# Early weight loads and splits, and the idle products at the entries, in a four-layer transformer kernel

### What does this kernel compute?

```python
x = x + 0.5 * L0_ffn(norm(x)); x = x + L0_attn(norm(x)); x = x + 0.5 * L0_ffn(norm(x))   # token-shift feed-forward
x = x + 0.5 * L1_ffn(norm(x)); x = x + L1_attn(norm(x)); x = x + 0.5 * L1_ffn(norm(x))   # GeLU mixture, rotary attention
x = x + 0.5 * L2_ffn(norm(x)); x = x + L2_attn(norm(x)); x = x + 0.5 * L2_ffn(norm(x))   # routed mixture, linear attention
x = x + 0.5 * L3_ffn(norm(x)); x = x + L3_attn(norm(x)); x = x + 0.5 * L3_ffn(norm(x))   # SwiGLU mixture, distance attention

def L1_ffn(x):   # 8 experts, top 2, computed densely
    g = softmax(x @ gate_w + gate_b); v, i = top_k(g, 2)
    h = gelu(x @ w1[e] + b1[e]); h = gelu(h @ w2[e] + b2[e]); out[e] = h @ w3[e] + b3[e]
    return sum(v * out[i])

def L2_ffn(x):   # 64 experts in 8 groups, top 4 groups, top 8 experts, and a shared one
    s = sigmoid(x @ router_w.T); w = normalized scores of the chosen 8
    return shared(x) + sum(w[e] * (silu(x @ gate[e]) * (x @ up[e])) @ down[e])

def L1_attn(x):  # 16 heads of 64
    q, k = rope(x @ wq.T + bq, x @ wk.T + bk); v = x @ wv.T + bv
    return softmax(causal(q @ k.T) / 8) @ v @ wo.T + bo
```

### What was edited?

Rotary attention, the routed mixture and the SwiGLU mixture are laid out anew in the arena, so that first weights lie where the stage before has nothing. Rotary's tables and weights are asked for without a wait, right behind the loads of the mixture before it. The second mixture of a layer asks for its first weights (3 of 8 for GeLU, 7 of 34 for the routed one, 4 of 9 for SwiGLU) once the attention's variance is out, and splits the first ones ahead of the tokens. The first mixture of a layer asks as soon as its layer begins, splits one high part ahead of the tokens, and has 10 idle products in place of 20. Four idle products are added behind the last work of a layer. Of the two copies of the transposed tokens the high one now comes first in two mixtures. The diff, cut:

```diff
@@ MixFfn.pe
         last.then_inc(s.v_ready, 1)
+        m.keep_busy(eng, m.bank[6], LEAVING * self.call)      # LEAVING = 4, ENTERING = 10
@@ GeluMoe
+    FIRST = 3
...
-        self.turn = Turn(m, self.norm, [(m.xt[:, :], None, None), (self.xh, None, None)])
+        self.turn = Turn(m, self.norm, [(self.xh, None, None), (m.xt[:, :], None, None)])
     def sync(self, eng):
-        eng.wait_ge(m.ln_var, self.norm.n + 1)
+        if self.call:
+            eng.wait_ge(m.ln_var, self.norm.n)
         for e in range(self.SLOTS):
+            if e == self.FIRST and self.call:
+                eng.wait_ge(m.ln_var, self.norm.n + 1)
             eng.dma_start(self.ring[e], m.ins["l1_w"][e]).then_inc(self.loads[e], 16)
     def pool(self, eng):
+        order = self.order()
+        early = self.FIRST * self.call
+        for e, i in order[:early]:
+            self.low(eng, e, i)
         self.norm.pool(eng)
-        for e, i in self.order():
+        for e, i in order[early:]:
             self.low(eng, e, i)
     def pe(self, eng):
-        self.turn.pe(eng, 20)
+        self.turn.pe(eng, 20 if self.call else ENTERING)
...
+        m.keep_busy(eng, m.bank[6], LEAVING * self.call)
     def act(self, eng):
+        order = self.order()[:self.FIRST]
+        early = self.FIRST if self.call else 1
+        for e, i in order[:early]:
+            self.high(eng, e, i)
         self.turn.act(eng)
-        self.high(eng, 0, 0)
-        self.high(eng, 1, 0)
-        self.high(eng, 0, 1)
+        for e, i in order[early:]:
+            self.high(eng, e, i)
@@ RoutedMoe
+    FIRST = 7
     def sync(self, eng):
-        eng.wait_ge(m.ln_var, self.norm.n + 1)
-        eng.dma_start(self.ring[:, 0, :], m.ins["l2_w"][0]).then_inc(self.loads[0], 16)
+        eng.dma_start(self.ring[:, self.place(0), :], m.ins["l2_w"][0]).then_inc(self.loads[0], 16)
...
         for p in range(1, PAIRS):
+            if p == self.FIRST and self.call:
+                eng.wait_ge(m.ln_var, self.norm.n + 1)
     def pool(self, eng):
+        early = self.SPLIT * self.call
+        for p in range(early):
+            self.low(eng, p)
         self.norm.pool(eng)
-        for p in range(self.SPLIT):
+        for p in range(early, self.SPLIT):
             self.low(eng, p)
     def pe(self, eng):
-        self.turn.pe(eng, 20)
+        self.turn.pe(eng, 20 if self.call else ENTERING)
...
+        m.keep_busy(eng, m.bank[6], LEAVING * self.call)
     def act(self, eng):
+        early = self.SPLIT if self.call else 1
+        for p in range(early):
+            self.high(eng, p)
         self.turn.act(eng)
-        self.high(eng, 0)
-        self.high(eng, 1)
+        for p in range(early, 2):
+            self.high(eng, p)
@@ layer, ScalarE
                 act.wait_ge(m.cleared, n)
+                act.sem_inc(m.entered, 1)
+                act.wait_ge(m.entered, n)
```

More of the change, by code:

```diff
@@ L35 @@
 ARENA = 28000
+AHEAD = 24096
+ENTERING, LEAVING = 10, 4
 PARTS = (NE + 1) * 4 * HID + 2 * S + 5 * 1024
@@ L127, in __init__ @@
         self.cleared = self.sem("cleared")
+        self.entered = self.sem("entered")
         self.stored = self.sem("stored")
@@ L400 @@
     SLOTS = 6
+    FIRST = 3
     def __init__(self, m, call):
-        self.m = m
+        self.m, self.call = m, call
         self.s = m.sems(f"l1f{call}", "const logits exp_in exp turned wt bias_ready h1_ready h2_ready gelu1 h1_high "
@@ L407, in __init__ @@
         self.loads = self.s[-self.SLOTS:]
-        *self.ring, self.h1, self.h2, self.gw, self.gb, self.b3, self.tri, self.w, self.g, self.q, self.wt = m.carve(
-            *[(self.RING,)] * self.SLOTS, (4, S), (4, S), (NE,), (TB, NE), (P,), (NE, NE), (TB, NE),
-            (TB * NE * NE,), (TB * NE * NE,), (S,))
+        own = [(self.RING,)] * (self.SLOTS - self.FIRST) + [(4, S), (4, S), (TB, NE), (TB * NE * NE,),
+                                                            (TB * NE * NE,), (S,)]
+        *later, self.h1, self.h2, self.w, self.g, self.q, self.wt = m.carve(*own)
+        used = sum(int(np.prod(shape)) for shape in own)
+        _, *first, self.gw, self.gb, self.b3, self.tri = m.carve(
+            (AHEAD,), *[(self.RING,)] * self.FIRST, (NE,), (TB, NE), (P,), (NE, NE))
+        assert used <= RotaryAttention.LOADS
+        self.ring = [*first, *later]
         self.xh, self.xl, self.wh, self.wl, self.w2h, self.w2l, self.h1h, self.h1l = m.carve(
@@ L628, in __init__ @@
         self.loads = [self.s.load0, self.s.load1, self.s.load2, self.s.load3]
-        *self.ring, self.sg, self.h, self.gw, self.tri, self.w, self.g, self.q, self.xa = m.carve(
-            *[(3 * HID,)] * self.SLOTS, (2, S), (4, S), (NE,), (NE, NE), (TB, NE + 1), (TB * NE * NE,),
+        _, *self.ring, self.sg, self.h, self.gw, self.tri, self.w, self.g, self.q, self.xa = m.carve(
+            (DistanceAttention.USED,), *[(3 * HID,)] * self.SLOTS, (2, S), (4, S), (NE,), (NE, NE), (TB, NE + 1), (TB * NE * NE,),
             (TB * NE * NE,), (S,))
@@ L839, in __init__ @@
         self.loads = self.s[-self.SLOTS:]
[L840 to L843, removed]
+        self.a, self.up, self.h, self.sc, self.sb_, self.g, self.q, self.w = m.carve(
+            (self.AHEAD, S), (self.UPS, S), (self.HIDDEN, S), (TB, E2), (TB, E2), (TB * E2,), (TB * E2,), (TB, E2))
+        consts = E2 + TB * E2 + G2 * G2
+        at = ARENA - consts - self.SLOTS * 3 * P
+        assert ARENA - consts - self.FIRST * 3 * P >= LinearAttention.USED
+        _, self.ring, self.rw, self.eb, self.tri = m.carve((at,), (self.SLOTS, 3 * P), (E2,), (TB, E2), (G2, G2))
         self.xh, self.xl, self.wh, self.wl, self.hl, self.dh, self.dl, self.hid_high, self.hid_rest = m.carve(
@@ L848, in __init__, with place @@
         self.norm = Norm(m, m.x, m.xn)
-        self.turn = Turn(m, self.norm, [(m.xt[:, :], None, None), (self.xh, None, None)])
+        self.turn = Turn(m, self.norm, [(self.xh, None, None), (m.xt[:, :], None, None)])
+    def place(self, p):
+        return self.SLOTS - 1 - p % self.SLOTS
     def sync(self, eng):
         m, s = self.m, self.s
-        eng.wait_ge(m.ln_var, self.norm.n + 1)
-        eng.dma_start(self.ring[:, 0, :], m.ins["l2_w"][0]).then_inc(self.loads[0], 16)
+        eng.dma_start(self.ring[:, self.place(0), :], m.ins["l2_w"][0]).then_inc(self.loads[0], 16)
         eng.dma_start(self.rw, m.ins["l2_router"]).then_inc(s.const, 16)
@@ L859, in sync @@
         for p in range(1, PAIRS):
+            if p == self.FIRST and self.call:
+                eng.wait_ge(m.ln_var, self.norm.n + 1)
             after(eng, s.y_done, p - self.SLOTS + 1)
-            eng.dma_start(self.ring[:, p % self.SLOTS, :], m.ins["l2_w"][p]).then_inc(self.loads[p % self.SLOTS], 16)
+            eng.dma_start(self.ring[:, self.place(p), :], m.ins["l2_w"][p]).then_inc(self.loads[p % self.SLOTS], 16)
     def loaded(self, eng, p):
@@ L867, in both @@
     def both(self, p):
-        return self.ring[:, p % self.SLOTS, 0:2 * P]
+        return self.ring[:, self.place(p), 0:2 * P]
     def high(self, eng, p):
@@ L888, in down_matrix @@
     def down_matrix(self, p):
-        return self.ring[:, p % self.SLOTS, 2 * P:3 * P]
+        return self.ring[:, self.place(p), 2 * P:3 * P]
     def parted(self, p):
@@ L1126, in silu @@
             eng.activation(self.a[:, p % self.AHEAD, :], m.bank[1 + p % 2][:, :], ACT.Silu).then_inc(s.silu, 1)
+        early = self.SPLIT if self.call else 1
+        for p in range(early):
+            self.high(eng, p)
         self.turn.act(eng)
-        self.high(eng, 0)
-        self.high(eng, 1)
+        for p in range(early, 2):
+            self.high(eng, p)
         eng.wait_ge(s.logits, 1)
         eng.activation(flat(self.sc), m.bank[5][:, 0:TB * E2], ACT.Exp, scale=-1.0).then_inc(s.exp, 1)
-        for p in range(2, self.SPLIT):
+        for p in range(max(early, 2), self.SPLIT):
             self.high(eng, p)
@@ L1753 @@
     WIDE = 4 * P + 4
+    LOADS = 2 * PAIRS * S + TB * H * 64
     def __init__(self, m):
@@ L1757, in __init__ @@
         s = self.s = m.sems("l1a", "const vconst w_in both_ready half rope v_ready v_out bo_ready bo_added")
-        self.w, self.tabs, self.t, self.wv, self.bv, self.wo, self.causal, self.q, self.k, self.v = m.carve(
-            (self.PAIRS, self.WIDE), (4, S), (4, S), (H * 64,), (H * 64,), (self.PAIRS, P), (S,), (self.PAIRS, S),
-            (self.PAIRS, S), (TB, H * 64))
+        self.q, self.k, self.v, self.w, self.tabs, self.t, self.wv, self.bv, self.wo, self.causal = m.carve(
+            (self.PAIRS, S), (self.PAIRS, S), (TB, H * 64), (self.PAIRS, self.WIDE), (4, S), (4, S), (H * 64,),
+            (H * 64,), (self.PAIRS, P), (S,))
         at = self.PAIRS * self.WIDE
         assert at >= LaneCore.RING * S
-        sc, _, pt = m.carve((LaneCore.RING, S), (at - LaneCore.RING * S,), (LaneCore.RING, S))
+        _, sc, _, pt = m.carve((self.LOADS,), (LaneCore.RING, S), (at - LaneCore.RING * S,), (LaneCore.RING, S))
```

(2 more changed lines are left out.)

### What does the profiler show before the change?

One profiled execution on the slowest core, in us unless ns is written; L12 is line 12 of the kernel. 1 busy time (PEld: TensorE's weight loads), 2 busy tenths in 40 slices (PEclk: granted clock), 3 DMA queues, 4 the chain that ended last, 5 costly groups with the idle time before them and its releaser, 6 DMA issues. The chain is left out here.

```text
span 920.4 us, 13836 instructions; the slowest of 8 cores (898.9 to 920.4 us)
## 1 busy us (share of the span) xinstructions
PE 804.0 (87%) x4613; PEld 573.0 (62%) x4613; DVE 559.8 (61%) x1425; ACT 436.6 (47%) x1022; POOL 241.4 (26%) x290
## 2 busy tenths in 40 slices
PE   4879899876989999969988998888788988987978
PEld 2436566555873366658865774478656756864757
DVE  4456667744446766625456884554568857755954
ACT  2357777416730166637647652200376603216942
POOL 1000000003215444543239740031396500000000
PEclk9665878997998999988999999688799998997999
DMA  4487999413113100031050301000512102200001
GB/s 139 133 233 240 258 325 322 136 27 114 47 57 114 48 2 2 1 140 46 1 179 19 87 18 41 0 1 2 132 57 78 34 1 88 70 4 0 2 26 35
DMA packets 32104, 75.05 MB, mean 82 GB/s; under 512 B 5009, under 2 KB 16289, under 8 KB 29730
## 3 DMA queue, kind: packets, MB, share of 16 engines
q1 hardware_dynamic: 32034, 74.16, 26.3%
HBM read 53.05 MB, written 21.10 MB: 81 GB/s over the span
## 5 line engine op out<-in xcount | busy, mean ns | idle before, releaser
L75 PE MATMUL bank<-parts 128*128 128x512 f32 (+1 forms) x346 | 144.0, 416 | 28.7 <-ACT arena L599 8.8
L76 PE MATMUL bank<-parts 128*128 128x512 f32 (+1 forms) x346 | 136.4, 394 | 0.0
L79 PE MATMUL bank<-parts 128*128 128x512 f32 (+1 forms) x346 | 136.0, 393 | 0.0
L1255 ACT ACTIVATE arena<-arena,small 128x512 f32<-128x512 f32 (+3 forms) x160 | 104.5, 654 | 65.6 <-DVE small L1242 65.3
L216 POOL TENSOR_TENSOR rstd<-var,mhalf 128x4 f32<-128x4 f32 (+1 forms) x15 | 14.5, 968 | 397.1 <-DVE var L202 397.1
L1242 DVE CUSTOM_DVE_ANT_0 arena<-bank,arena 128x512 f32<-128x512 f32 (+3 forms) x128 | 74.4, 583 | 52.7 <-PE bank L1229 45.5
L75 PEld LDWEIGHTS bank<-parts 128*128 128x128 f32 x346 | 67.6, 195 | 55.6 <-issue 23.6
L1287 PE MATMUL bank<-mats,arena 128*128 128x128 f32 x544 | 96.5, 312 | 1.5 <-ACT arena L1255 0.6
L1287 PEld LDWEIGHTS bank<-mats,arena 128*128 128x128 f32 x544 | 65.5, 155 | 38.2 <-issue 26.3
L79 PEld LDWEIGHTS bank<-parts 128*128 128x128 f32 x346 | 68.2, 197 | 14.3 <-DVE parts L681 0.5
L1301 DVE COPY arena<-bank 128x512 f32<-128x512 f32 (+2 forms) x112 | 70.3, 628 | 10.4 <-PE bank L1287 10.3
(11 more groups left out here) (316 smaller groups left out, 1500.2 us busy)
## 6 DMA issues: line engine op xcount, KB each, us to landing
shift<-arena SPq DMA_DIRECT2D x16, 1280.0 KB, 9.4
arena<-shift SPq DMA_DIRECT2D x16, 1024.0 KB, 10.1
arena<-in_l_w SPq DMA_DIRECT2D x68, 192.0 KB, 4.6
arena<-in_l_w SPq DMA_DIRECT2D x16, 514.0 KB, 6.2
arena<-in_l_w SPq DMA_DIRECT2D x9, 384.0 KB, 3.3
arena<-in_l_qk SPq DMA_DIRECT2D x8, 258.0 KB, 2.6
stacks<-in_stacks SPq DMA_DIRECT2D x1, 1280.0 KB
arena<-in_l_w SPq DMA_DIRECT2D x9, 128.0 KB, 2.0
```

The lines of the kernel that those rows point to most:

```text
L75: pe.matmul(out, wh, xh, start=start, stop=False)
L76: pe.matmul(out, wl, xh, start=False, stop=False)
L79: return pe.matmul(out, wh, xl, start=False, stop=stop)
L1255: eng.activation(sc, sc, ACT.Exp, scale=-1.0, bias=self.at(self.stats, i), accum_out=self.sum_of(i)).then_inc(s.exp, 1)
```

### How long did it take before?

| | |
|---|---|
| time, median of 3 | 917.11 us (917.03 to 917.85) |
| profiled execution | 922.33 us; span of the slowest core 920.4 us |
| spans of the cores | 898.9 to 920.4 us |
| mean granted clock of TensorE | 0.892 to 0.911 |
| PE busy | 804.0 us (87%) |
| DVE busy | 559.8 us (61%) |
| ACT busy | 436.6 us (47%) |
| POOL busy | 241.4 us (26%) |
| DMA | 75.05 MB, mean 82 GB/s |

### What was expected?

TensorE was taken to wait at stage starts for tokens or weights, then be nearly always busy. Terms of 6.5, 2.8, 2.5, 0.3, 1.5 and 1.0 sum to 14.6 us, giving 902.5; with some loss 903.5, range 898 to 910 (8 in 10).

### Faster or slower?

Change in run time: -1.3%.

The kernel after takes 0.987 of the time before (95% interval 0.984 to 0.990): 11.9 us off 917.1, with a range of 8.9 to 14.9. Three of its six runs on record took 904.74, 906.26 and 907.59 us; in the other three (918.5, 924.81 and 927.79) the lowest mean clock of a core was 0.859 to 0.888, against 0.900 to 0.904, and the ratio leaves them out, while the median of the first four, 912.38, holds two of them. The forecast was 903.5 us.

A forecast was written before the change was run, and what follows sets the result against it.

The forecast's parts named there:

- A start's gain lasts to the stage's end: In every stage touched, TensorE waits at the start, then is nearly always busy, so time won there should last.
- Rotary attention 6.5 us, of which 5.8 are waiting for weights and tables and 0.7 slow products: Rotary attention's start: with everything loaded a stage ahead, the first rotation starts near 274.8 instead of 280.57; 6.5 us won.
- First GeLU mixture 2.5 us, the hold of the transposes by the idle products: First GeLU mixture's entry: same shape as layer 2's entry, where 20 idle products hold the transposes; 2.5 us won.
- First routed mixture 2.8 us, the time for which the idle products held the transposes: Layer 2's entry: 20 idle products hold transposes until 472.17; ten end near 469, and earlier requests land in time; 2.8 us.
- First SwiGLU mixture 0.3 us, and the clock may be lost: Layer 3's entry: tokens came last already, so 0.3 us won; TensorE then idles 3 us, which may cost the clock.
- Second GeLU mixture 1.5 us, for an earlier first split: Second GeLU mixture's start: waits 3.62 us for its first split; after the norm's slip, 1.5 of about 3 us remain.
- The slip of the norm behind three splits: Second GeLU mixture: three splits of 2.7 us on GpSimd stand ahead of the reciprocal root, delaying the norm by 1.4 us.
- Second routed mixture 1.0 us, the wait for the router constants: Second routed mixture's start: waits for router constants until 658.3 with tokens ready at 657.4; 1 us won.
- The strongest way to a slower kernel, the clock at three entries: Half the idle products drop the clock at three entries, early splits hold norms, some 6 us each: 921 us; slower: 0.02.

### Why was the prediction right in its sum and wrong in its terms?

The kernel is faster mainly because TensorE comes to its first products sooner at the starts of three stages: rotary attention (3.1 us, with its weights loaded a stage ahead, and its first products at the full clock on every core), the first GeLU mixture (3.8, with fewer idle products ahead of the transposes and earlier weights) and the first routed mixture (2.8, the same). With rotary's requests alone moved ahead rotary attention won its 3.1 us; with the old number of idle products alone put back the two first mixtures lost 2.2 and 2.4 us of their gain, and with their late requests alone put back 2.4 and 1.2. The second GeLU mixture won 2.0 us, of which only 0.7 is an earlier first product; the rest came with less time at the half clock (6.8 us against 11.0) and was not traced further. That is 11.7 us; 0.8 are given back elsewhere in the stages touched, which leaves 10.9, and 0.987 of 917.1 us is 11.9 less. All lengths are medians of eight cores, from one stage's variance to the next one's.

- "A start's gain lasts to the stage's end": right. On the core from which rotary attention was forecast, the first rotation came 5.3 us earlier and the stage went from 128.5 to 122.2 us, 6.3 of the 6.5 forecast.
- "Rotary attention 6.5 us, of which 5.8 are waiting for weights and tables and 0.7 slow products": the step that failed, in size for the kernel and in part in its cause. It was read from the slowest core alone. There the first rotation was said to wait for the tables until 280.57; but they had landed at 276.0, and TensorE released the rotation, as its first products, behind a wait of 3.64 us for the weights, came 0.85 us apart at the half clock. On seven cores the wait for the weights was 2.4 us, and four of these were never at the half clock: their stage took 124.5 to 124.6 us. With rotary's requests alone moved ahead every core took 122.2 us, so the gain was 2.3 to 6.3 and 3.1 in the median.
- "First GeLU mixture 2.5 us, the hold of the transposes by the idle products": the mechanism held, the term was too small; 3.8 us were measured. The transposes came 2.0 us behind the variance in place of 5.0, and the first product 4.2 in place of 8.2 (medians): one more us came behind the transposes, where TensorE had stood 2.62 us for GpSimd's first split and now stood 1.3. The forecast had priced the transposes alone. Putting back 20 idle products (and taking away the four behind the layer before) cost 2.2 us, putting back the late requests 2.4. With the four products TensorE's gap at the layer's border was 1.51 us in place of 2.44, and an idle product took 0.26 us at the full clock, in place of 0.31 to 0.38 at a mean granted clock of 0.61 to 0.76.
- "First routed mixture 2.8 us, the time for which the idle products held the transposes": measured 2.8. The transposes came 2.0 to 2.6 us behind the variance in place of 5.0 in the median; with 20 idle products alone put back they came at 5.0 again and 2.4 us were lost.
- "First SwiGLU mixture 0.3 us, and the clock may be lost": +0.2 us. The first part won 0.9 us and the second lost 1.1; TensorE stood 2.78 us ahead of the transposes, and its first products came 0.43 us apart at a granted clock of 0.55; before, they were at the full clock on seven of eight cores, and from the fifth on 0.23 us apart there. The Trainium skill, "TensorE: Matmul & The Clock Gate", section "What's actually happening", says that an idle array falls back from 2.4 to 1.2 GHz; by that rule the trace agrees. With 20 products put back the two parts together were 56.2 us against 56.0, so halving them there neither paid nor cost.
- "Second GeLU mixture 1.5 us, for an earlier first split": measured 2.0, but not by that step alone. On the core of the forecast the first product came 1.5 us earlier, as forecast; in the median of eight it was 0.7. Of the 2.0 us, 1.0 was there with rotary's requests alone moved ahead, where nothing is split early, along with less half clock (7.8 us against 11.0). The slip of the norm behind three splits was forecast as 1.4 us and was 1.3.
- "Second routed mixture 1.0 us, the wait for the router constants": wrong in sign, +0.6. The wait was there on two cores only, the one that was read and one more; in the median the first product came 4.0 us behind the variance before and after, and the stage won 0.3 us. The four early splits on GpSimd made two operations of VectorE behind linear attention slower by 0.9 us. This term, contention of the two engines, was missing from the forecast altogether.

The forecast's errors went both ways: 3.4 us too much at rotary attention and 1.6 at the second routed mixture, 1.3 and 0.5 too little at the GeLU mixtures. The SwiGLU term was 0.5 us too much as well, and 1.0 us had been allowed for losses without a cause named. That the total, 903.5, came so near to about 905.2 by the ratio is in part luck.

The strongest way to a slower kernel, the clock at three entries, did not come about: time at the half clock in the first GeLU and routed mixtures fell from 12.6 to 10.2 and from 2.8 to 1.7 us. At the SwiGLU mixture's entry it rose from 0.6 to 2.1 us, which the stage's earlier start outweighed to within 0.2 us.

Open: a small gain may be in the sum of the clock's changes in stages that the change does not touch; these vary by up to 16 us from core to core, and neither trace can settle it.

### What carries over to other kernels?

Before a wait goes into a sum, look on every core at what ended it and at the clock of the engine that ended it: the slowest core's trace gave twice the median here, and what had been read as a wait for the tables was a wait for products at the half clock. Work that is filled in ahead of the norm should be looked at for what it runs beside, not only for what it delays: the same kind of splits cost 0.9 us ahead of a norm, beside VectorE's work; 1.3 us where they held a norm's reciprocal root; and 1.7 to 1.8 us right behind the root. And an engine that is kept busy on purpose must be free again when its input comes; with ten idle products it was, and twenty held the transposes by 3 us.

### What did the runs show of the hardware?

VectorE's four operations of 128x128 (one SBUF input, per-partition scalars) took 1.12 us alone and 2.79 to 2.94 us beside GpSimd's `TENSOR_TENSOR` on 128x256, and two `TENSOR_TENSOR` on 128x512 with both inputs in SBUF took 1.20 and 1.10 us in place of 0.69; GpSimd's splits took 2.77 and 3.25 us for four. Beside a single split, at layer 2's entry, the four operations of 128x128 took 1.55 us. The Trainium skill, "SBUF — State Buffer", section "Who interferes with whom", says that the two engines share one pair of ports, which whoever comes first holds for its whole instruction, and that `tensor_scalar` in a two-port mode and a `tensor_tensor` with two SBUF inputs both contend. By that rule the trace agrees: both kinds of VectorE operation got longer beside a GpSimd operation that reads SBUF. Which single split held which operation the merged rows don't show.

TensorE's clock made more of the difference between cores than the transfers did. At rotary attention's start before, the first weights (258 KB behind 1 MB of tables) landed 5.5 to 5.7 us behind the variance on seven cores and 6.8 on the eighth. TensorE stood 2.35 to 2.50 us for them on the seven; three of these then ran their products at the half clock, 0.85 us from one to the next, and four stayed at the full one, 0.43 us. The eighth stood 3.64 us and ran at the half clock. So about the same pause cost one core its clock and not another; why was not tried.
